# Stacked queries and keys: rows of the copies, and which engine issues them

### Which function is being tuned?

```python
def attention(q, k, v, v_mask, Wq, Wk, Wv):          # 16 heads of depth 16
    wq = (q @ Wq).reshape(b, sq, HEADS, DEPTH).transpose(0, 2, 1, 3)
    wk = (k @ Wk).reshape(b, sk, HEADS, DEPTH).transpose(0, 2, 1, 3)
    wv = (v @ Wv).reshape(b, sk, HEADS, DEPTH).transpose(0, 2, 1, 3)
    scores = einsum('bhqd,bhkd->bhqk', wq, wk) / sqrt(DEPTH)
    scores = scores - (1 - v_mask) * NEG - causal
    out = einsum('bhqk,bhkd->bhqd', softmax(scores), wv)
    return out.transpose(0, 2, 1, 3).reshape(b, sq, LATENT)

def experts(x, Wg, W1, W2, W3):                       # 8 experts, top 2
    weights = softmax of the two largest of x @ Wg, zero for the other experts
    return sum over e of ((silu(x @ W1[e]) * (x @ W2[e])) @ W3[e]) * weights[e]

x = x + tanh(g_xattn) * attention(layernorm(x), ctx, ctx, mask, Wq, Wk, Wv)
x = x + tanh(g_ffn) * experts(layernorm(x), Wg, W1, W2, W3)
```

### What was edited?

Copy r of a stack goes to rows r, r + 4, r + 8 and so on of its half, instead of the 16 rows from 16 r on; the stacks of queries and of keys are permuted alike. In every batch SyncE issues the query stacks of the lower half of the partitions and GpSimd those of the upper half, four copies each. GpSimd does so right behind the addition into `x_res`. TensorE waits for both engines' copies.

```diff
--- before.py
+++ after.py
@@ -256,7 +256,7 @@
         STEPS = HEADS
         LOAD_C, LOAD_X = 1, 13
         STACK = 16 * 2 * 4
-        Q_POOL, K_POOL = 16 * 2, 16 * 4
+        K_POOL = 16 * 4
         LAG = 3
 
         CONTEXT, KEYS, NORMS, QUERIES, VALUES = 0, (2, 3), 5, (7, 8), (10, 11)
@@ -288,7 +288,7 @@
 
             for parity in parities:
                 for r in copies:
-                    rows = slice(64 * parity + DEPTH * r, 64 * parity + DEPTH * (r + 1))
+                    rows = slice(64 * parity + r, 64 * (parity + 1), 4)
                     engine.dma_start(dst[rows, :, :].bitcast(fp32).rearrange("p i s -> p (i s)"),
                                      parts[part][64 * parity:64 * (parity + 1), :, :].bitcast(fp32)
                                      .rearrange("p k s -> p (k s)")).then_inc(done, 16)
@@ -345,15 +345,15 @@
                     sp.dma_start(out_t[before].rearrange("o p t d -> (o p) t d"), x_res[1 - par][:, :, :]).then_inc(x2_stored, 16)
                 if nxt:
                     passed(q_upper, b + 2)
-                    stack(sp, parities, q_stack[1 - par], q_parts, (0, 1), 0, q_stacked)
+                    stack(sp, (0,), q_stack[1 - par], q_parts, (0, 1), 0, q_stacked)
                     passed(q_out, b + 2)
-                    stack(sp, range(2), q_stack[1 - par], q_parts, (2, 3), 1, q_stacked)
+                    stack(sp, (0,), q_stack[1 - par], q_parts, (2, 3), 1, q_stacked)
                 if prev:
                     sp.wait_ge(xn2_made, QT * b)
                     sp.dma_start(xn_t[before].rearrange("o p t d -> (o p) t d"), xn2_b[:, :, :]).then_inc(xn2_stored, 16)
                 if nxt:
                     if not now:
-                        sp.wait_ge(q_stacked, STACK - Q_POOL)
+                        sp.wait_ge(q_stacked, STACK // 2)
                     load_expert(b + 1)
 
             one_round(-1, 1, prev=False, now=False)
@@ -399,14 +399,19 @@
                         stack(pool, (1,), k_stack[0], k_parts, (0, 2), 0, k_stacked_pool)
                         pool.wait_ge(k_out, 1)
                         stack(pool, (1,), k_stack[0], k_parts, (1, 3), 1, k_stacked_pool)
-                        pool.wait_ge(q_upper, 1)
-                        stack(pool, (1,), q_stack[0], q_parts, (0, 1), 0, q_stacked_pool)
                 if prev and (now or nxt):
                     pool.wait_ge(x_copied, b)
                     pool.sem_inc(passed_pool, 1)
                     pool.wait_ge(a_out, FREE_A + QT * b)
                     pool.sem_inc(passed_pool, 1)
                     pool.tensor_tensor(x_res[1 - par][:, :, :], x_res[1 - par][:, :, :], attn[:, :, :], ALU.add).then_inc(x2_made, 1)
+                if nxt:
+                    pool.wait_ge(q_upper, b + 2)
+                    pool.sem_inc(passed_pool, 1)
+                    stack(pool, (1,), q_stack[1 - par], q_parts, (0, 1), 0, q_stacked_pool)
+                    pool.wait_ge(q_out, b + 2)
+                    pool.sem_inc(passed_pool, 1)
+                    stack(pool, (1,), q_stack[1 - par], q_parts, (2, 3), 1, q_stacked_pool)
                 if prev:
                     pool.wait_ge(ve2, b)
                     pool.tensor_tensor(ln2_rs[:, :], ln2_ve[:, :], neg_half[:, :], ALU.pow).then_inc(rstd2, 1)
@@ -973,9 +978,9 @@
 
 
                 if n == 0:
-                    pe.wait_ge(q_stacked, STACK * b + STACK - Q_POOL)
+                    pe.wait_ge(q_stacked, STACK // 2 * (b + 1))
                     pe.wait_ge(k_stacked, STACK * b + STACK - K_POOL)
-                    pe.wait_ge(q_stacked_pool, Q_POOL)
+                    pe.wait_ge(q_stacked_pool, STACK // 2 * (b + 1))
                     pe.wait_ge(k_stacked_pool, K_POOL)
                 if (par, n) == (0, 0):
                     pe.wait_ge(masked, HEADS * b + n + 2)
```

### What does the profiler show before the change?

One profiled execution on the slowest core, in us unless ns is written; L12 is line 12 of the kernel. 1 busy time (PEld: TensorE's weight loads), 2 busy tenths in 40 slices (PEclk: granted clock), 3 DMA queues, 4 the chain that ended last, 5 costly groups with the idle time before them and its releaser, 6 DMA issues.

```text
span 540.6 us, 9617 instructions
## 1 busy us (share of the span) xinstructions
PE 483.6 (89%) x2722; PEld 328.8 (61%) x2723; DVE 285.0 (53%) x934; ACT 233.5 (43%) x522; POOL 159.7 (30%) x159
## 2 busy tenths in 40 slices
PE   6669798989898989898769999999999999999981
PEld 5546576757575767665658465665666566566650
DVE  4058697969696978798592232233233223223330
ACT  2148587868677767786100222222222222222220
POOL 4320111102020201100165034434443443443422
PEclk9969899989898999999995999999999999999996
DMA  4979698988979696921100022322232232233321
GB/s 133 156 192 129 185 141 223 133 214 129 225 111 230 98 214 110 171 86 36 41 0 29 21 40 39 45 52 39 40 57 39 39 49 48 39 47 50 40 30 19
DMA packets 37415, 50.24 MB, mean 93 GB/s; under 512 B 4944, under 2 KB 24016, under 8 KB 37392
## 3 DMA queue, kind: packets, MB, share of 16 engines
q1 hardware_dynamic: 24752, 34.23, 33.3%
q0 software_dynamic: 7824, 11.15, 13.2%
q10 hardware_dynamic: 4816, 4.59, 2.9%
HBM read 23.73 MB, written 9.44 MB: 61 GB/s over the span
## 4 chain that ended last, share of the span: by engine, by line
PE 55%; DMA 13%; DVE 12%; SPq 7%; issue 6%; POOL 3%; ACT 1%; POOLq 0%; DVEq 0%; ACTq 0%
PE bank L1138 25%; PE bank L1154 12%; DMA q_stack<-q_parts 10%; SPq L292 6%; DVE probs L685 3%; PE bank L1001 3%; PE bank L1147 3%; PE bank L929 3%; PE bank L1015 2%; PE bank L988 2%; DMA out_rows<-y,scatter_row 2%; DVE probsT L693 2%; PE bank L1128 2%; POOL x_res L409 1%; PE bank L917 1%
## 5 line engine op out<-in xcount | busy, mean ns | idle before, releaser
L1138 PE MATMUL bank<-w_sb,rowsT 128*128 x312 | 147.3, 595 | 0.8 <-ACT rowsT L602 0.7
L524 ACT ACTIVATE probs<-probs,neg_max 128x256 f32<-128x256 f32 x256 | 113.5, 502 | 8.7 <-DVE neg_max L685 8.2
L685 DVE CUSTOM_DVE_ANT_0 probs<-bank,penalty 128x256 f32<-128x256 f32 x256 | 95.6, 418 | 36.9 <-PE bank L988 23.1
L880 DVE TENSOR_TENSOR hid<-bank,sig 128x512 f32<-128x512 f32 x39 | 27.0, 692 | 148.1 <-ACT sig L594 148.1
L462 POOL DMA_INDIRECT out_rows<-y,scatter_row x39 | 61.9, 1587 | 128.9 <-DVE y L887 119.9
L602 ACT ACTIVATE rowsT<-bank 128x256 f32<-128x256 f32 x39 | 15.0, 384 | 157.0 <-PE bank L1128 157.0
L1138 PEld LDWEIGHTS bank<-w_sb,rowsT 128*128 128x128 f32 x312 | 55.5, 190 | 43.3 <-issue 41.8
L1001 PE MATMUL bank<-ident,probs 128*128 128x128 f32 x512 | 81.0, 284 | 0.0
L1154 PE MATMUL bank<-w_sb,hidT 128*128 x312 | 73.7, 380 | 0.9 <-ACT hidT L598 0.9
L1001 PEld LDWEIGHTS bank<-ident,probs 128*128 128x128 f32 x512 | 60.9, 146 | 17.9 <-issue 10.7
L1154 PEld LDWEIGHTS bank<-w_sb,hidT 128*128 128x128 f32 x312 | 56.4, 190 | 7.7 <-issue 1.6
(11 more groups left out here) (135 smaller groups left out, 506.6 us busy)
## 6 DMA issues: line engine op xcount, KB each, us to landing
w_sb<-in_L_ffn_W SPq DMA_DIRECT2D x24, 512.0 KB, 7.5
q_stack<-q_parts SPq DMA_DIRECT2D x62, 128.0 KB, 5.0
k_stack<-k_parts SPq DMA_DIRECT2D x60, 128.0 KB, 5.2
out_rows<-x_res SPq DMA_DIRECT2D x8, 256.0 KB, 2.9
xn_rows<-xn_b SPq DMA_DIRECT2D x8, 256.0 KB, 5.4
c_in<-in_ctx ACTq DMA_DIRECT2D x7, 256.0 KB, 2.7
x_in<-in_x ACTq DMA_DIRECT2D x7, 256.0 KB, 7.7
mask_in<-in_mask_BxS_ik ACTq DMA_DIRECT2D x7, 128.0 KB, 8.0
```

The lines of the kernel that those rows point to most:

```text
L524: ins = act.activation(probs[:, n % NSM, t, :], probs[:, n % NSM, t, :], ACT.Exp, bias=neg_max[:, n % NSM, t:t + 1], scale=-1.0)
L685: ins = dve.tensor_tensor_reduce(out=probs[:, n % NSM, t, :], in0=score_bank(b_par, n)[:, t * S:(t + 1) * S], in1=penalty[b_par][:, t, :], ...
L1138: ins = pe.matmul(dst[par][:, :], rowsT[:, par, k * P:(k + 1) * P], w[:, bass.ds(e * (KC * H) + k * H, H)], start=k == 0, stop=k == KC - 1)
```

### What were the times without the change?

| | |
|---|---|
| time, median of 3 runs | 546.85 us (543.37 to 549.0) |
| profiled execution, its own time | 542.34 us |
| its span in the profile | 540.6 us |
| busy: TensorE, VectorE, ScalarE, GpSimd | 89%, 53%, 43%, 30% |
| copies that build the query stacks | 62 issued by SyncE, 2 by GpSimd, 128 KB each |
| median from issue to landing, SyncE's and GpSimd's | 5.0 us, 10.5 us |
| attention, about | the first 250 us of the span |

### Faster or slower?

Run time went down by 5.7%.

| | before | after |
|---|---|---|
| time, median of 4 runs | 546.95 us (543.37 to 549.0) | 516.07 us (513.24 to 516.57) |
| span of the profiled execution | 540.6 us | 514.4 us |
| first scores of the first batch | 31.08 us | 23.54 us |
| first scores of the second batch | 57.01 us | 45.21 us |
| first scores of the eighth batch | 229.14 us | 201.41 us |

The ratio is 0.9431, 95% interval [0.9371, 0.9491]: 5.7% faster.

What follows compares the result with a forecast made beforehand. The prediction held that slow query-stack copies delay the kernel once per batch. Savings of 17 us in seven later batches and 6 us in the first, 23 us, less 2 us for new waits, net 21 us: 526 us, between 514 and 541 us.

Steps and rivals of the forecast that it cites:

- the crowding of 16 neighbouring rows: Query-stack copies: each sends 128 KB into 16 neighbouring rows, taken as the cause of 129 to 145 GB/s against 379 GB/s.
- the third batch's stall: Before the scores at 113.30 us: TensorE idle about 2.4 us of 108 to 114 us, waiting for query-stack copies.
- 2.4 us of TensorE's idle time in each of seven later batches: Wait for the query stacks before the scores, expected gone in seven later batches: 17 us together.
- 6 of the 9 us: First batch's wait for its query stacks, TensorE working 1.77 of 11 us: some 6 us of 9 us saved.
- The new waits: VectorE and ScalarE, busy for nearly all of 108 to 110 us, may take 2 us of the saving back.
- The sum: Whole kernel: 17 us from later batches and some 6 us from the first, together 23 us; net 21 us.
- four issues less on SyncE: Query-stack copies: four of SyncE's eight issues go to GpSimd, which has time, about 2.4 us at 0.6 us each.

### Why was the prediction right, and where it was short?

**The cause was right.** The prediction took the crowding of 16 neighbouring rows for what made the stack copies slow, since the DMA engines were full at 129 to 145 GB/s with stacks and at 379 GB/s with weights. With only the rows spread, and every issue left where it was, the kernel took 510.67 us against 546.52 us (0.9347 [0.9293, 0.94]), and the first batch's copies ran at 299 to 309 GB/s. With only the issues moved, and the rows crowded, it took 535.86 us (0.9759 [0.9674, 0.9844]) and they stayed at 157 to 162 GB/s. The rows of the copies are the main cause of the measured gain: alone they give all of it. Where the prediction speaks of the third batch's stall, it is the one ahead of the fourth batch's scores.

**How far to spread.** One step further than the prediction went: 16 rows taken from 32 gave 515.82 us and 269 to 270 GB/s, the same as 16 from 64. In the Trainium skill, page SBUF — State Buffer, section "Door 1: The DMA port swizzle", a transfer's rate goes by how many DMA ports its rows reach, and rows 0 to 31 reach as many as rows 0 to 63, twice those of rows 0 to 15; it gives 104 GB/s for rows 0 to 15, 189 for 0 to 31 and 196 for 0 to 63. These runs agree in the pattern, half the rate for 16 neighbours and none gained from 32 to 64. They do not agree in the height: copies to both halves of the partitions were under way together and reached 265 to 309 GB/s in the stretches read here. That the ports are what holds the rate down is not shown by these runs; they show only that the rows do.

**In the steady rounds the clock was left out.** The prediction took 2.4 us of TensorE's idle time in each of seven later batches, 17 us. From the first batch's scores to the eighth's the time fell by 20.2 us (198.06 to 177.87 us), but only 9.9 us of that are idle time (18.22 to 8.29 us). The other 10.3 us are TensorE's own work, done in 169.58 instead of 179.84 us at a mean granted clock of 1.00 instead of 0.94. Before the change the clock fell to 0.50 in the first batch's stall, and at the end of five of the seven later ones or just behind it. A full round with such a fall had 26.5 to 26.7 us of TensorE work, the one whose clock stayed at 1.00 had 25.09 us, and after the change a full round has 25.0 us. The trace before showed both, the idle time and the low clock behind it, and only the first was in the sum.

**The first batch was nearly right.** The prediction took 6 of the 9 us that TensorE stood idle; its first scores came 7.5 us earlier (31.08 to 23.54 us).

**The new waits were sized too small.** The prediction let VectorE and ScalarE take 2 us back. The waits for the query stacks that went from these seven rounds came to 14.7 us, and idle time fell by only 9.9 us, so other waits took about 4.8 us back. Most of that is TensorE's wait for `xn_b`, VectorE's normed x, which rose from 1.6 to 5.5 us in the rounds. The part behind the eighth batch's scores took another 1.5 us longer (312.99 against 311.46 us).

**The sum came near partly by luck.** For the idle time of the later batches the prediction had 17 less 2, so 15 us, and the trace has 9.9; for the clock it had nothing, and the trace has 10.3 us. The two errors go opposite ways. In spans the changes are 7.5 and 20.2 less 1.5, the 26.2 us by which the profiled span fell, where the prediction had 21. The medians are 30.9 us apart (546.95 and 516.07 us), as the profiled execution of the kernel before, 542.34 us, was one of its shorter ones; the forecast was 526 us.

**The second half of the change was taken for a help.** The prediction counted four issues less on SyncE, 2.4 us, among what brings the stacks in sooner. That is so only while the copies are slow: with crowded rows GpSimd's issues saved 10.7 us (546.52 to 535.86 us). With spread rows the copies keep up with one engine's issues: 128 KB each 0.6 us are 218 GB/s, an estimate from the two figures, and with the rows alone the DMA engines were busy only 0.60 to 0.65 of the time from 88 to 92 us, while the fourth batch's stacks were copied. So from the second batch on the stacks are there before TensorE asks. On one chip the kernel then took 510.55 us without GpSimd's issues and 514.23 us with them, and 514.63 us when only the later batches used them. Timed earlier and not side by side, the two had been 510.67 and 516.07 us. Their cost is small, its size loose and its mechanism not settled; a gain from them showed in neither comparison.

### What carries over to other kernels?

When DMA engines show as full, look at the GB/s beside the share. Here crowded copies moved 157 to 162 GB/s at a share of 1.05 to 1.09, and the same copies with spread rows 299 to 309 GB/s at 1.04: half the rate at the same share can point at where the bytes go and not at how many there are, and the order of the destination rows may be free to choose. When a stall of the bottleneck engine is priced, look for the slower clock behind it as well; in these seven rounds it was worth as much as the idle time saved (10.3 and 9.9 us). Ask, too, what the engine will wait for next once the first wait is gone. Two remedies for one wait need not add up: once the copies were quick, moving their issues had nothing left to save.

### What was not expected of the hardware?

A copy's rate saturated at a spread of 32 rows: 16 of 16 rows ran at 129 to 162 GB/s, 16 of 32 at 269 to 270 and 16 of 64 at 265 to 309, in the stretches read here. Putting crowded copies in two queues hardly raised the rate (148 to 154 GB/s with two from 100 to 104 us, 129 to 145 with one from 108 to 112 us, both in a steady round), while changing one slice of rows doubled it.
